# Row statistics of the second layer's first norm taken in the first layer's expert slots, on one Trainium2 core

## The diff under test

Each row of `x_mid` grows from 128 to 130 numbers. In the first layer's slots VectorE takes statistics of the finished tile (`y_stats`, `y_moments`), writes mean and variance behind the row, and the scatter, now behind them, carries them along. The second layer's load brings them back, and GpSimd reads them from the rows; all of VectorE's `first_moments` of the second layer go. `scales` of all batches run ahead of the mix, groups 2 and 3 as one batch. In the first layer ScalarE takes three of the four relu chunks from slot 9 on to the last (before: three in slots 9 to 12, two after). On ScalarE the gates of group 0 come ahead of the normalization of group 2.

```diff
@@ -20,6 +20,8 @@
+XM = P + 2
+
 RSTD = P
@@ -27,8 +29,7 @@
 NORM_BATCHES = [[0], [1], [2, 3], [4, 5], [6, 7]]
-MIX_NORM_BATCHES = [[0], [1], [2], [3], [4, 5], [6, 7]]
-EARLY_NORMS = 2
+MIX_NORM_BATCHES = [[0], [1], [2, 3], [4, 5], [6, 7]]
 ROUTE_BATCHES = [[g] for g in range(8)]
@@ -52,7 +53,7 @@
-ALL, WIDE = 9, 13
+ALL, WIDE = 9, (39, 13)
@@ -108,7 +109,7 @@
     sorted_tiles = [a.rearrange("(n p) w -> n p w", p=P) for a in sorted_rows]
-    x_mid = nc.dram_tensor("x_mid", [TOK, D], F32).ap()
+    x_mid = nc.dram_tensor("x_mid", [TOK, XM], F32).ap()
     x_src = [x_tok, x_mid]
@@ -239,7 +241,7 @@
         hT = [sb(f"hT{b}", [P, C, P]) for b in range(NB)]
-        ys = [sb(f"ys{b}", [P, D]) for b in range(ND)]
+        ys = [sb(f"ys{b}", [P, XM]) for b in range(ND)]
@@ -327,9 +331,9 @@
-        def on_act(i):
-
-            return C if i < ALL else C // 2 + 1 if i < WIDE else C // 2
+        def on_act(l, i):
+
+            return C if i < ALL else C // 2 + 1 if i < WIDE[l] else C // 2
@@ -360,7 +364,7 @@
                 src = x_src[l].rearrange("(n p) d -> p n d", p=P)
-                sp.dma_start(rows[:, tiles(g), 0:D], src[:, tiles(g), :]).then_inc(s_x_in[g], 16)
+                sp.dma_start(rows[:, tiles(g), 0:(D, XM)[l]], src[:, tiles(g), :]).then_inc(s_x_in[g], 16)
@@ -459,13 +463,11 @@
                 if S is BS:
-                    if b < EARLY_NORMS:
-                        pool.wait_ge(BS["ve1"], b + 1)
-                    else:
-                        pool.wait_ge(BS["st1"], 2 * (groups[-1] + 1))
-                        nc.gpsimd.tensor_scalar(nmean1[:, t], mv1[:, t, 0], -1.0, None, ALU.mult)
-                        nc.gpsimd.tensor_scalar(veps1[:, t], mv1[:, t, 1], EPS, None, ALU.add).then_inc(BS["ve1p"], 1)
-                        pool.wait_ge(BS["ve1p"], b - EARLY_NORMS + 1)
+                    for g in groups:
+                        pool.wait_ge(s_x_in[g], 32)
+                    nc.gpsimd.tensor_scalar(veps1[:, t], column(P + 1, t), EPS, None, ALU.add)
+                    nc.gpsimd.tensor_scalar(nmean1[:, t], column(P, t), -1.0, None, ALU.mult).then_inc(BS["ve1"], 1)
+                    pool.wait_ge(BS["ve1"], b + 1)
                     nc.gpsimd.tensor_tensor(rstd1[:, t], veps1[:, t], neg_half[:, 0:n], ALU.pow).then_inc(BS["rs1"], 1)
@@ -527,10 +529,10 @@
                 b = i % ND
-                pool.wait_ge(s_ys, l * ST + i + 1)
+                pool.wait_ge((s_ymv, s_ys)[l], l * ST + i + 1 if l == 1 else i + 1)
                 pool.indirect_dma_start(x_new[l], bass.IndirectOffsetOnAxis(ap=xs[b][:, IDC:IDC + 1].bitcast(I32),
                                                                             axis=0),
-                                        ys[b][:], None, bounds_check=last_token, oob_is_err=False
+                                        ys[b][:, 0:(XM, D)[l]], None, bounds_check=last_token, oob_is_err=False
                                         ).then_inc(s_sct[b], 16)
@@ -583,13 +585,9 @@
-            for b in range(4):
+            for b in range(len(MIX_NORM_BATCHES)):
                 scales(BS, b)
             for k in range(NG + 1):
-                if k == 1:
-                    scales(BS, 4)
-                if k == 2:
-                    scales(BS, 5)
                 send_tiles(1, BS, SENDS_OF_MIX[k][0])
@@ -741,10 +739,10 @@
                     evac_xT(BS, k + 1, "mix")
+                if k == 0:
+                    gates_of_mix(0)
                 if k + 2 < NG:
                     norm(BS, k + 2)
-                if k == 0:
-                    gates_of_mix(0)
                 if k == LASTG:
@@ -831,14 +829,9 @@
-            def first_moments(l, g):
-                dve.wait_ge(s_x_in[g], 16 * (l + 1))
-                moments((AS, BS)[l], 1, g)
-                if l == 1 and g < EARLY_NORMS:
-                    t = tiles(g)
-                    dve.wait_ge(BS["st1"], 2 * g + 2)
-                    nc.vector.tensor_scalar(nmean1[:, t], mv1[:, t, 0], -1.0, None, ALU.mult)
-                    nc.vector.tensor_scalar(veps1[:, t], mv1[:, t, 1], EPS, None, ALU.add).then_inc(BS["ve1"], 1)
+            def first_moments(g):
+                dve.wait_ge(s_x_in[g], 16)
+                moments(AS, 1, g)
@@ -1111,7 +1104,7 @@
                     else:
-                        last = nc.vector.tensor_scalar(xn[0][:, j], val(j), mv1[:, j, 0:1], rstd1[:, j:j + 1],
+                        last = nc.vector.tensor_scalar(xn[0][:, j], val(j), rows[:, j, P:P + 1], rstd1[:, j:j + 1],
                                                        ALU.subtract, ALU.mult)
@@ -1150,11 +1143,6 @@
                     placed(1, BS, k - 2)
-                if k == 0:
-                    first_moments(1, 5)
-                    first_moments(1, 6)
-                if k == 1:
-                    first_moments(1, 7)
                 if k == LASTG - 1:
@@ -1277,9 +1265,17 @@
                         dve.wait_ge(s_pre, l * ST + i + 1)
-                    nc.vector.scalar_tensor_tensor(out=ys[b][:], in0=bank[6 + i % 2][:, 0:P],
+                    nc.vector.scalar_tensor_tensor(out=ys[b][:, 0:D], in0=bank[6 + i % 2][:, 0:P],
                                                    scalar=xs[b][:, GATE:GATE + 1], in1=xs[b][:, 0:D],
                                                    op0=ALU.mult, op1=ALU.add).then_inc(s_ys, 1)
+
+                def y_stats(i):
+                    dve.wait_ge(s_ys, i + 1)
+                    nc.vector.bn_stats(ystats[i % 2][:], ys[i % ND][:, 0:D]).then_inc(s_yst, 1)
+
+                def y_moments(i):
+                    dve.wait_ge(s_yst, i + 1)
+                    nc.vector.bn_aggr(ys[i % ND][:, D:XM], ystats[i % 2][:]).then_inc(s_ymv, 1)
@@ -1296,8 +1292,12 @@
                 for i in range(ST):
+                    if l == 0 and i > 0:
+                        y_stats(i - 1)
                     if i + 3 < ST:
                         norm_rows(i + 3)
+                    if l == 0 and i > 0:
+                        y_moments(i - 1)
                     if i + 1 < ST:
@@ -1326,6 +1326,9 @@
                         slot_table(l, final, (i - TABLE_AT,))
+                if l == 0:
+                    y_stats(ST - 1)
+                    y_moments(ST - 1)
@@ -1333,25 +1336,20 @@
             nc.vector.memset(cover[:], 0.0)
-            first_moments(0, 0)
-            first_moments(0, 1)
+            first_moments(0)
+            first_moments(1)
             norm_half(AS)
             for g in range(2, 5):
-                first_moments(0, g)
+                first_moments(g)
             dve.wait_ge(s_const, 2)
...
             experts(0)
-            first_moments(1, 0)
-            first_moments(1, 1)
             norm_half(BS)
-            first_moments(1, 2)
-            first_moments(1, 3)
             dve.wait_ge(s_decay, 2)
             scan_mix(0)
-            first_moments(1, 4)
             for k in range(NG):
@@ -1708,9 +1706,7 @@
             pe.wait_ge(s_x_in[0], 32)
-            keep_clock(2)
-            pe.wait_ge(BS["ve1"], 1)
-            keep_clock(2)
+            keep_clock(4)
             transpose_x(BS, 0)
```

More of the change, by code:

```diff
@@ L174, in hybrid_block @@
         nmean1 = sb("nmean1", [P, NT])
+        ystats = [sb(f"ystats{p}", [P, 6]) for p in range(2)]
         veps1 = sb("veps1", [P, NT])
@@ L260, in hybrid_block @@
                                                 "dmax rden lold lnew").split()}
-        BS = {n: sem(f"b_{n}") for n in BOTH + "ve1 ve1p scan mix sig vm x2T x2Te logits lnew".split()}
+        BS = {n: sem(f"b_{n}") for n in BOTH + "ve1 scan mix sig vm x2T x2Te logits lnew".split()}
         s_le = [sem(f"s_le{l}") for l in range(2)]
@@ L289, in hybrid_block @@
         s_ys = sem("s_ys")
+        s_yst = sem("s_yst")
+        s_ymv = sem("s_ymv")
         def stage_of_batch(b):
@@ L555, in first_indirect @@
                 pool.indirect_dma_start(x_new[0], bass.IndirectOffsetOnAxis(ap=pad[:, IDC:IDC + 1].bitcast(I32), axis=0),
-                                        pad[:, 0:P], None, bounds_check=last_token, oob_is_err=False
+                                        pad[:, 0:XM], None, bounds_check=last_token, oob_is_err=False
                                         ).then_inc(s_sent[0][0], 16)
@@ L768, in relu @@
                     act.wait_ge(s_hA, l * ST + i + 1)
-                    for c in range(on_act(i)):
+                    for c in range(on_act(l, i)):
                         last = nc.scalar.activation(hT[i % NB][:, c], bank[2 + i % 2][:, c * P:(c + 1) * P], ACT.Relu,
@@ L1097, in attn_slot @@
                 if k == 0:
-                    first_moments(0, 5)
-                    first_moments(0, 6)
+                    first_moments(5)
+                    first_moments(6)
                     mix_weights(0)
                 if k == 1:
-                    first_moments(0, 7)
+                    first_moments(7)
             def norm_half(S):
@@ L1264, in hidden @@
```

(12 more changed lines are left out.)

## The computation

```python
x = x + _L0_attn_a_ref(_layernorm(x, axis=-1), ...)     # linear attention
x = x + _L0_ffn_ref(_layernorm(x, axis=-1), ...)        # experts, first layer
x = x + _L0_attn_b_ref(_layernorm(x, axis=-1), ...)     # decaying scan, then a gated product
x = x + _L0_ffn_ref(_layernorm(x, axis=-1), ...)        # experts, second layer
...
def _layernorm(x, axis=-1, eps=1e-05):
    m = jnp.mean(x, axis=axis, keepdims=True)
    v = jnp.var(x, axis=axis, keepdims=True)
    return (x - m) / jnp.sqrt(v + eps)
```

## Where the time went without the edit

| What | Value |
|---|---|
| median of 3 runs | 301.19 us (301.01 to 303.72) |
| the profiled execution: its own time, its span | 301.99 us, 300.3 us |
| TensorE products, busy | 278.1 us (93%) |
| VectorE, busy | 238.6 us (79%) |
| ScalarE, busy | 183.3 us (61%) |
| GpSimd, busy | 225.7 us (75%) |
| BATCH_NORM_STATS2 of one tile (first norms, both layers) | 276 ns mean, x76 listed |
| one relu chunk on VectorE, on ScalarE | 346 ns, 373 to 380 ns |
| copy of an expert's first weights (ScalarE), per slot | 635 ns |
| scatter to x_mid (GpSimd), per slot | 1,010 ns, 2.3 us to landing |

### One profiled run, no edit

The page is one execution under the profiler, slowest core; times in us unless marked ns, Lnnn a source line. Parts: engine busy times, 40 slices in busy tenths (PEclk is TensorE's granted clock), DMA queues, the critical chain, the costliest instruction groups (busy, mean ns, idle before and its releaser), DMA issues.

```text
span 300.3 us, 7709 instructions
## 1 busy us (share of the span) xinstructions
PE 278.1 (93%) x2179; PEld 242.9 (81%) x2179; DVE 238.6 (79%) x1018; ACT 183.3 (61%) x543; POOL 225.7 (75%) x296
## 2 busy tenths in 40 slices
PE   7989999986899999999999899999799799999994
PEld 7556676764599999999984688877599799999994
DVE  4888999999787887777753999888977499777773
ACT  2876666532489876666630774652399566666661
POOL 3868388887878888887562757888578888888654
PEclk9999999999999999999999999999999799999998
DMA  6898810001332554321105400111321455332100
GB/s 183 244 353 222 89 40 29 27 29 33 96 75 80 127 110 112 90 74 61 33 5 170 113 0 1 45 48 45 75 81 48 116 120 111 102 95 58 46 25 2
DMA packets 32521, 25.64 MB, mean 85 GB/s; under 512 B 6000, under 2 KB 28785, under 8 KB 32480
## 3 DMA queue, kind: packets, MB, share of 16 engines
q1 hardware_dynamic: 27328, 16.51, 23.2%
q0 software_dynamic: 4576, 8.54, 8.7%
q10 hardware_dynamic: 576, 0.10, 0.2%
HBM read 14.57 MB, written 11.53 MB: 87 GB/s over the span
## 4 chain that ended last, share of the span: by engine, by line
PE 52%; DVE 16%; POOL 16%; issue 7%; DMA 6%; SPq 1%; ACT 0%; DVEq 0%; POOLq 0%; ACTq 0%
PE pair L1648 20%; PE pair L1634 14%; POOL sorted L511 10%; PE bank L1634 5%; POOL rows L485 3%; DVE stats L826 3%; PE bank L1624 2%; DMA sorted<-rows,place 2%; DVE zT L1066 2%; DMA rows<-x_mid 1%; DMA xs<-sorted 1%; DVE mv L831 1%; PE pair L1473 1%; DVE qk L1059 1%; PE pair L1419 1%
## 5 line engine op out<-in xcount | busy, mean ns | idle before, releaser
L1648 PE MATMUL pair<-w2s,hT 128*128 x624 | 83.6, 278 | 0.6 <-issue 0.4
L511 POOL DMA_INDIRECT sorted<-rows,place x64 | 64.7, 1010 | 17.8 <-issue 15.3
L1648 PEld LDWEIGHTS pair<-w2s,hT 128*128 128x128 f32 x624 | 76.5, 194 | 1.0 <-issue 0.7
L1634 PE MATMUL pair<-xsT,w1s 128*128 128x128 f32 x432 | 60.3, 277 | 0.9 <-ACT xsT L765 0.9
L1634 PEld LDWEIGHTS pair<-xsT,w1s 128*128 128x128 f32 x432 | 54.4, 194 | 1.7 <-DVE tm L1134 1.0
L688 ACT COPY w1s<-w1all 128x516 f32 x78 | 49.4, 635 | 3.6 <-DVE etab L1208 2.5
L531 POOL DMA_INDIRECT out<-ys,xs x39 | 39.4, 1009 | 12.7 <-DVE ys L1280 7.3
L531 POOL DMA_INDIRECT x_mid<-ys,xs x39 | 39.4, 1010 | 12.4 <-DVE ys L1280 7.2
L765 ACT COPY xsT<-bank 128x128 f32<-128x128 f32 x78 | 20.8, 267 | 43.5 <-PE bank L1624 41.6
L1280 DVE SCALAR_TENSOR_TENSOR ys<-pair,xs 128x128 f32<-128x128 f32 x78 | 27.2, 349 | 24.4 <-PE pair L1648 24.3
L1270 DVE TENSOR_SCALAR hT<-pair,w1s 128x128 f32<-128x128 f32 x112 | 34.4, 346 | 1.3
(11 more groups left out here) (172 smaller groups left out, 522.5 us busy)
## 6 DMA issues: line engine op xcount, KB each, us to landing
xs<-sorted SPq DMA_DIRECT2D x78, 66.0 KB, 1.8
w1all<-in_L_ffn_W_b SPq DMA_DIRECT2D x8, 258.0 KB, 6.0
rows<-in_L_attn_a_x SPq DMA_DIRECT2D x8, 256.0 KB, 4.0
w2s<-in_L_ffn_W SPq DMA_DIRECT2D x8, 256.0 KB, 6.0
rows<-x_mid SPq DMA_DIRECT2D x8, 256.0 KB, 4.9
sorted<-pad SPq DMA_DIRECT2D x30, 66.0 KB, 3.3
sorted<-rows,place POOLq DMA_INDIRECT x64, 2.4
x_mid<-ys,xs POOLq DMA_INDIRECT x39, 2.3
```

Source lines behind the costliest of these rows:

```text
L511: pool.indirect_dma_start(sorted_rows[l], bass.IndirectOffsetOnAxis(ap=place[:, t:t + 1], axis=0), rows[:, t, :], None).then_inc(s_sent[l] ...
L1634: mm = nc.tensor.matmul(bank[2 + 2 * half + i % 2][:, c * P:(c + 1) * P], w1s[i % NW][:, f:f + P], xsT[i % NB][:], start=True, stop=True)
L1648: mm = nc.tensor.matmul(bank[6 + i % 2][:, 0:P], hT[i % NB][:, c], w2s[:, bass.ds(e, 1), c, :].rearrange("p o d -> p (o d)"), start=(c == ...
```

## Forecast, written ahead of the run

It took different engines to bound the first layer's slots (TensorE full in 120 to 150 us) and the seam. Sum: 301.2 + 0.5 (slots) - 0.5 (first transpose, net) - 1.0 (VectorE's lead) = 300.2 us, range 297.9 to 302.7.

## On the chip

The edit cost 1.2% of the run time.

| | before | after |
|---|---|---|
| median | 301.1 us (300.32 to 303.72, 6 runs) | 304.52 us (303.28 to 307.11, 6 runs) |
| ratio, 95% interval | | 1.0119 [1.0072, 1.0166] |
| the profiled execution: time, span | 301.99 us, 300.3 us | 307.11 us, 305.4 us |
| VectorE, ScalarE busy | 238.6, 183.3 us | 236.5, 189.5 us |

A forecast was written before the change was run, and what follows sets the result against it.

The forecast's parts named there:

- VectorE's load in the slots: First layer's slots: a statistics pair adds about 0.44 us of VectorE per slot; slots 9 to 12, without relief, lose 0.5 us.
- Slots from 13 on cost nothing: First layer from slot 13: a relu of 0.35 us leaves VectorE for ScalarE, so both engines still fit.
- A later last scatter, plus 0.5 us: At the seam, the last scatter waits for its moments and for a later predecessor: plus 0.5 us.
- The first transpose 0.5 us sooner, net: At the seam, the first transpose comes forward about 1.0 us, less 0.5 for the later scatter: 0.5 us net.
- First scan 1.4 us sooner, first product with the gates 2.5 us sooner: Second layer's mix: the scan (168.54 us) moves forward about 1.4 us, the product with the gates (174.44 us) about 2.5 us.
- 1.0 us for VectorE's lead in the mix: After the seam, VectorE's lead is worth perhaps 1 us where the mix is not TensorE's.
- The reordering on ScalarE: Gates ahead of group 2's normalization move that piece back about 1.2 us; TensorE's next slot keeps most of its old time.
- a case on the slower side: VectorE overflows in slots 0 to 12, about 5 us, half shown by TensorE; reordered normalization gives nothing back: 304.5 us.
- all of the slower side: Whole kernel: the outcome of a slower time, beyond the band of within 1%, given a chance of 0.11.

## Looking back

### Why the prediction was wrong

The prediction was 300.2 us, within 297.9 to 302.7; the kernel took 304.52 us. The main cause is the two statistics operations that VectorE got in slots 1 to 12 of the first layer, where no relu chunk is taken from it. With these operations left out of slots 0 to 12 alone, and kept in the 26 others, the kernel took 301.53 us, the time of the kernel before (0.9998 [0.9962, 1.0034]). With the statistics, the scatter's wait and the moved relu chunk added to the kernel before, and its seam left as it was, it took 304.76 us.

- **VectorE's load in the slots: the step that failed.** The prediction booked 0.5 us lost, for slots 9 to 12 only. It measured 3.0 us: the distance from slot 0's addition of the residual to slot 12's went from 23.79 to 26.83 us, and from slot 0's to slot 38's, the last, from 71.36 to 74.35. Slots 1 to 8 were left out of the sum. There VectorE has no relu of its own to compute, but runs the routing of the last group and the tables of the slots to come. The chain of waits of the kernel before shows what was missed: in slots 2 to 5 it runs through VectorE alone, so nothing there could hide added work, and slot 1's addition to slot 5's went from 7.68 to 9.29 us. A busy share hides this: over slots 0 to 12 VectorE was busy 80% of the time before and is 83% after. The cost to use was 0.46 us for each pair in VectorE's timeline. An estimate from it is 5.5 us over 12 slots, of which 3.0 showed; the other 2.5 fit the slack of some slots (VectorE had waited 0.41 to 1.17 us in them, four times, for TensorE or a load).
- **Slots from 13 on cost nothing: right.** From slot 12 to slot 38 it was 47.57 us before and is 47.52 us. In 120 to 150 us ScalarE went from 20.74 to 24.63 us busy and VectorE from 23.30 to 25.59, and TensorE stayed full. Only the last slot's addition follows the one before it by 1.10 us in place of 0.89, and with the statistics left out it still did (1.09).
- **A later last scatter, plus 0.5 us: right in kind.** From the last addition to the issue of the load it went from 3.23 to 3.55 us, so 0.3.
- **The first transpose 0.5 us sooner, net: failed.** The rows were ready 0.5 us sooner, 9.43 us after the last addition in place of 9.95. But TensorE runs twelve idle products in this seam, and the transposes came 10.10 us after it, against 10.11. With two fewer they came after 8.85 us.
- **First scan 1.4 us sooner, first product with the gates 2.5 us sooner: right in kind.** Counted from the last addition, they came 11.42 us after it in place of 12.37, and 16.26 in place of 18.27, so 0.95 and 2.0 us sooner.
- **1.0 us for VectorE's lead in the mix: too much.** The reordering on ScalarE was forecast to push group 2's normalization back 1.2 us, with TensorE keeping most of its old time. It pushed that group's transposes back 1.8 us against group 0's (7.71 us behind them in place of 5.92), and TensorE idled 2.27 us. With the old order put back it was 5.93 us, and seam and mix, from the last addition of the first layer's slots to the first of the second's, took 62.04 us in place of 63.90. With the new order, in the run with statistics from slot 13 on, which had the full clock there, it took 63.81 us: a gain of 0.1 us.

The sum by what was measured is 301.1 + 3.0 (slots) - 0.1 (seam and mix, the later scatter in it) = 304.0 us, against 304.52 us, and 304.17 us where before and after are compared at a clock of 0.994. The rest lies within the spread of the runs.

The prediction also named a case on the slower side: VectorE overfull in slots 0 to 12 with about 5 us, of which TensorE shows half, and nothing gained from the reordering, for 304.5 us. Its mechanism came true (5.5 us of added work, 3.0 shown, 0.1 gained), while all of the slower side was given 0.11. That its figure met the measured time is partly luck: 301.2 us and half of 5 us make 303.7, or 304.2 with the later scatter.

TensorE's clock must be kept apart from the cause. In the profiled run of the kernel after, the stretch of 176 to 179 us, in which TensorE was busy only 0.91 us of 3.00 as it waited for the late normalization, was followed by a mean granted clock of 0.62 in 179 to 183 us, so partly 1.2 and partly 2.4 GHz:

```profile
176.00:179.00 3.00, 0.91 (x5) 0.45 (x3) 2.51 (x4) 2.06 (x6) 2.82 (x3) 1.00 0.03 8
179.00:183.00 4.00, 3.82 (x13) 3.14 (x14) 2.59 (x10) 2.25 (x6) 2.56 (x5) 0.62 0.00 0
```

Two other profiled runs kept the reordering and left out all statistics, or those of slots 0 to 12. TensorE idled the same time in them (2.27 and 2.28 us), and neither lost the clock there. The Trainium skill says in "TensorE: Matmul & The Clock Gate", section "What's actually happening", that the gated clock is the default and activity releases it. The fall above agrees with that; that the two other runs kept the clock shows that such a gap does not always bring it.

### What to carry to other kernels

Before work is moved into a pipelined loop, measure its cost as the distance between starts on the engine's timeline, gaps between its own operations included, and set it against the slack of every iteration, the first ones above all, where set-up work rides along. A relief given to the engine in later iterations, where another engine is the bound, paid nothing back for the earlier ones here. And when a wait is shortened at a seam, look at what else holds the next engine there: here a fixed count of idle products, and an order on a third engine, kept nearly all that was saved (63.81 us in place of 63.90).

### What the hardware showed that was not expected

GpSimd's operations take longer when they begin while VectorE's scan runs. With ScalarE's old order (group 2's normalization ahead of the gates) and two idle products fewer, the 8-column addition began 0.19 us into the scan and ended at 173.18 us, where the scan ended at 173.14: 1.08 us in place of 0.25. (Spans on GpSimd are rough in the profile, but ends that meet to 0.04 us are hard to take for chance.) In the kernel after, the power on the same 8 columns took 2.59 us beside a scan, and 1.67 us without one:

```profile
172.79 1.23 DVE L1118 TENSOR_TENSOR_SCAN sc<-decay,xnT 128x512 f32<-128x512 f32 x1 [2.55 <-ACT xnT L630]
172.89 2.59 POOL L471 TENSOR_TENSOR rstd<-veps,neg_half 128x8 f32<-128x8 f32 x1
...
177.30 1.67 POOL L471 TENSOR_TENSOR rstd<-veps,neg_half 128x8 f32<-128x8 f32 x1
```

The Trainium skill tells of this in "SBUF — State Buffer", section "SBUF: two separate sides": VectorE with two inputs from SBUF and GpSimd take a shared port pair in turns, each for its whole instruction, whichever starts first. The traces agree where the scan starts first. Where the power started first, they do not show the other half: with the old order and all idle products a power of 1.67 us began at 172.20 us and the scan, at 172.39, still took its 1.23 us.
